# A six-layer stack of projections: from its second layer on, the rounded weight parts come by a casting transfer that GpSimd asks for

### What is the reference?

```python
DIM, DEPTH, HEADS, DIM_HEAD, WINDOW, INNER = 128, 6, 16, 64, 32, 1024
def attn_layer(x, Wqkv, qs, ksc, Wo):          # Wqkv: 128 x 3072, fp32
    qkv = x @ Wqkv
    q, k, v = jnp.split(qkv, 3, -1)            # each to 16 heads of 64
    q = l2norm(q) * qs; k = l2norm(k) * ksc
    q = q * cos * scale + rotate_half(q) * sin * scale
    k = k * cos / scale + rotate_half(k) * sin / scale
    out = local_attention(q, k, v)             # windows of 32 rows, each with the one before
    return out.reshape(b, n, INNER) @ Wo
def ffn_layer(x, g, bln, W1, b1, W2, b2):
    hg = layernorm(x) * g + bln; hg = hg @ W1 + b1
    a, gate = jnp.split(hg, 2, -1)
    return a * gelu(gate) @ W2 + b2
for i in range(DEPTH):
    x = attn_layer(shift_tokens(x), Wqkv[i], q_scale[i], k_scale[i], Wo[i]) + x
    x = ffn_layer(shift_tokens(x), ln_g[i], ln_b[i], W1[i], b1[i], W2[i], b2[i]) + x
```

### What was edited?

For layers from the second on (l >= HIGH_LOADS = 1) ScalarE no longer writes w_hi. GpSimd starts one transfer per layer from the fp32 weights in HBM into w_hi (fp32r); the transfer casts. For the second layer it is started after GpSimd's subtractions of the first; for the later ones it is a step (high) in the second unit of layer l, for layer l + 2. GpSimd's subtractions then wait for both transfers and no longer for ScalarE. The raw weights come by one transfer of whole rows in place of three, so the value columns are no longer regrouped in SBUF: the two value chunks are read by the matmuls as 64-column runs with a stride (columns_of), and the value matmuls wait for the last subtraction. All tables of slots are new; of them only the spacing, GpSimd's and SyncE's are shown.

```diff
--- before.py
+++ after.py
@@ -175,27 +175,29 @@
...
-LATE_SPACING = 87
...
-POOL_AT = (dict(cos0=40, cos1=11, add0=1, add1=29, cos2=66, add2=65, cos3=38, add3=57, lo0=132, lo1=21, lo2=52),
-           dict(cos0=61, cos1=98, add0=35, add1=42, cos2=49, add2=92, cos3=22, add3=18, lo0=39, lo1=34, lo2=32))
-SP_AT = (dict(st0=68, st1=4, pair0=0, pair1=40, w_proj=88, w_rest=29, out=249),
-         dict(st0=6, st1=0, pair0=100, pair1=67, w_proj=106, w_rest=67, out=195))
+LATE_SPACING = 203
...
+POOL_AT = (dict(cos0=26, cos1=33, add0=89, add1=8, cos2=65, add2=168, cos3=19, add3=171, lo0=134, lo1=46, lo2=173,
+                high=169),
+           dict(cos0=19, cos1=11, add0=0, add1=41, cos2=30, add2=90, cos3=73, add3=183, lo0=25, lo1=198, lo2=182,
+                high=82))
+SP_AT = (dict(st0=31, st1=28, pair0=125, pair1=51, w_proj=178, w_rest=226, out=444),
+         dict(st0=64, st1=63, pair0=215, pair1=122, w_proj=209, w_rest=131, out=299))
...
     "pe_s smax exp pe_pT pT pe_o att pe_oT oT pe_wo z_mid ln_xc ln_sq ln_var ln_sd hn pe_w1 gelu hh pe_w2 z_out "
     "final pe_out out_rows own_dve own_act "
     "ld_ident ld_x ld_first ld_rows ld_wmod0 ld_wmod0r ld_wmod1 ld_qkv0 ld_w0 ld_rf ld_const ld_gain ld_gate ld_in0 ld_in1 ld_out0 ld_out1 "
     "ld_proj ld_rest0 ld_rest1 v2_0 v2_1 st_v0 st_v1 st_out").split()
 
 N_W0 = 5
-N_PROJ = 3
 N_REST = 1 + 1 + NJ
 QK_EVACS = 4
 QK_CHUNKS = 4
 NCHUNK = 6
 SPLIT_ORDER = (0, 2, 1, 3, 4, 5)
+HIGH_LOADS = 1
 PAIR_DMAS = 4
 ZERO_KT = TC
 ZEROS = ZERO_KT + 2
@@ -402,6 +404,13 @@
 def split_number(l, i):
 
     return NCHUNK * l + SPLIT_ORDER.index(i) + 1
+
+
+def columns_of(w, i):
+
+    if i < 4:
+        return w[:, i, :]
+    return w[:, 4:6, :].rearrange("p n (hp r e) -> p r (n hp) e", r=2, e=DH)[:, i - 4, :, :]
 
 
 def half(h):
@@ -690,11 +699,11 @@
         def product(bank, i, first=False):
 
             x_hi, x_lo = k.x_parts[c][:, 0, :], k.x_parts[c][:, 1, :]
-            w_hi, w_lo = k.w_hi[par][:, i, :], k.w_lo[par][:, i, :]
+            w_hi, w_lo = columns_of(k.w_hi[par], i), columns_of(k.w_lo[par], i)
             if first:
                 pe.wait_ge(s["x_hi"], v + 1)
             if c == 0:
-                pe.wait_ge(s["w_lo"], split_number(l, i))
+                pe.wait_ge(s["w_lo"], split_number(l, i if i < 4 else NCHUNK - 1))
             pe.matmul(bank[:, :], x_hi, w_hi, start=True, stop=False)
             pe.matmul(bank[:, :], x_hi, w_lo, start=False, stop=False)
             if first:
@@ -935,11 +944,7 @@
 
         i = SPLIT_ORDER[m]
         if m == 0:
-            act.wait_ge(s["ld_proj"], 16 * N_PROJ * (l + 1))
-            if l >= 2:
-
-                act.wait_ge(s["pe_qk"], QK_CHUNKS * TC * (l - 1))
-                act.wait_ge(s["pe_v"], 2 * TC * (l - 1))
+            act.wait_ge(s["ld_proj"], 16 * (l + 1))
         act.activation(k.w_hi[l % 2][:, i, :], k.w_raw[:, i, :], ACT.Copy).then_inc(s["w_hi"], 1)
 
     def layer_norm(tag):
@@ -1093,7 +1098,7 @@
                 exp_ln()
 
         def high(j):
-            if l < DEPTH - 1:
+            if l + 1 < HIGH_LOADS:
                 split_high(l + 1, NCHUNK // TC * c + j)
 
         def square_state():
@@ -1584,12 +1589,26 @@
     def split_low(l, m):
 
         i = SPLIT_ORDER[m]
-        pool.wait_ge(s["w_hi"], NCHUNK * l + m + 1)
+        if l < HIGH_LOADS:
+            pool.wait_ge(s["w_hi"], NCHUNK * l + m + 1)
+        elif m == 0:
+            pool.wait_ge(s["ld_high"], 16 * (l - HIGH_LOADS + 1))
+            pool.wait_ge(s["ld_proj"], 16 * (l + 1))
         pool.tensor_tensor(k.w_lo[l % 2][:, i, :], k.w_raw[:, i, :], k.w_hi[l % 2][:, i, :], ALU.subtract)\
             .then_inc(s["w_lo"], 1)
 
+    def load_high(l):
+
+        if l >= 2:
+            pool.wait_ge(s["pe_qk"], QK_CHUNKS * TC * (l - 1))
+            pool.wait_ge(s["pe_v"], 2 * TC * (l - 1))
+        pool.dma_start(k.w_hi[l % 2][:, :, :].rearrange("p n e -> p (n e)"), k.a["L1_ffn_Wqkv"][l])\
+            .then_inc(s["ld_high"], 16)
+
     for m in range(NCHUNK):
         split_low(0, m)
+    for l in range(HIGH_LOADS, 2):
+        load_high(l)
 
 
     pool.wait_ge(s["ln_out_d"], TC)
@@ -1645,6 +1664,9 @@
         low(1)
         yield from t.to("lo2")
         low(2)
+        yield from t.to("high")
+        if c == 1 and l + 2 < DEPTH:
+            load_high(l + 2)
 
     interleave([(LATE_SPACING * v, unit(v)) for v in range(NU)])
 
@@ -1657,12 +1679,7 @@
         if l:
 
             sp.wait_ge(s["w_lo"], NCHUNK * l)
-        sp.dma_start(raw[:, 0:4, :].rearrange("p n e -> p (n e)"), w[:, 0:2 * INNER]).then_inc(s["ld_proj"], 16)
-
-        src = w[:, 2 * INNER:].rearrange("d (hp r e) -> d r hp e", r=2, e=DH)
-        for r in range(2):
-            sp.dma_start(raw[:, 4 + r, :].rearrange("d (hp e) -> d hp e", e=DH), src[:, r, :, :])\
-                .then_inc(s["ld_proj"], 16)
+        sp.dma_start(raw[:, :, :].rearrange("p n e -> p (n e)"), w[:, :]).then_inc(s["ld_proj"], 16)
 
```

More of the change, by code:

```diff
@@ L197 @@
-SP_AT = (dict(st0=68, st1=4, pair0=0, pair1=40, w_proj=88, w_rest=29, out=249),
-         dict(st0=6, st1=0, pair0=100, pair1=67, w_proj=106, w_rest=67, out=195))
+LATE_SPACING = 203
+PE_AT = (dict(qk0=6, qk1=0, v0=58, qk2=70, qk3=30, v1=55, tqk0=118, tqk1=81, tqk2=127, s0=92, tqk3=150, s1=198,
+              tp0=121, a0=280, tp1=251, a1=300, to0=279, to1=241, wo0=289, wo1=301, xc=326, var=335, up0=370,
+              up1=327, up2=329, down0=403, down1=363, down2=390, out=431),
+         dict(qk0=20, qk1=14, v0=13, qk2=49, qk3=94, v1=120, tqk0=34, tqk1=131, tqk2=147, s0=171, tqk3=142,
+              s1=206, tp0=160, a0=210, tp1=190, a1=266, to0=313, to1=260, wo0=298, wo1=274, xc=323, var=280,
+              up0=335, up1=325, up2=319, down0=383, down1=381, down2=327, out=281))
@@ new lines @@
+ACT_AT = (dict(raw0=5, raw1=34, sq0=63, v0=73, raw2=54, raw3=67, norm0=84, sq1=18, v1=92, norm1=98, hi0=52,
+               tqk0=79, tqk1=106, tqk2=119, hi1=9, tqk3=208, exp0=150, hi2=99, tp0=142, exp1=221, tp1=247, o0=270,
+               o1=289, lnsq=311, rstd=335, table=316, gelu0=326, gelu1=406, gelu2=387, out=482),
+          dict(raw0=13, raw1=9, sq0=21, v0=48, raw2=45, raw3=65, norm0=41, sq1=75, v1=107, norm1=76, hi0=123,
+               tqk0=77, tqk1=22, tqk2=168, hi1=171, tqk3=203, exp0=191, hi2=198, tp0=170, exp1=210, tp1=242,
+               o0=291, o1=230, lnsq=302, rstd=318, table=342, gelu0=398, gelu1=372, gelu2=351, out=462))
@@ new lines @@
+DVE_AT = (dict(sin0=61, sin1=2, ss0=21, sin2=78, sin3=17, nrm0=101, ss1=99, nrm1=123, nrm2=145, nrm3=158,
+               smax0=174, smax1=203, att0=256, att1=271, z_mid=313, hn=372, hh0=407, hh1=318, hh2=346, z_out=429),
+          dict(sin0=48, sin1=35, ss0=54, sin2=37, sin3=90, nrm0=97, ss1=92, nrm1=43, nrm2=135, nrm3=179, smax0=219,
+               smax1=249, att0=261, att1=265, z_mid=332, hn=353, hh0=377, hh1=281, hh2=352, z_out=385))
+POOL_AT = (dict(cos0=26, cos1=33, add0=89, add1=8, cos2=65, add2=168, cos3=19, add3=171, lo0=134, lo1=46, lo2=173,
+                high=169),
+           dict(cos0=19, cos1=11, add0=0, add1=41, cos2=30, add2=90, cos3=73, add3=183, lo0=25, lo1=198, lo2=182,
+                high=82))
@@ L208 @@
     "pe_spT spT pe_at1 x3 "
-    "zpad one_v zero_kv w_hi w_lo x_hi x_lo pe_qk raw sq sq_sum norm rot_cos rot_sin rot_add nrm pe_qkT qkT pe_v vn "
+    "zpad one_v zero_kv w_hi ld_high w_lo x_hi x_lo pe_qk raw sq sq_sum norm rot_cos rot_sin rot_add nrm pe_qkT qkT pe_v vn "
     "pe_s smax exp pe_pT pT pe_o att pe_oT oT pe_wo z_mid ln_xc ln_sq ln_var ln_sd hn pe_w1 gelu hh pe_w2 z_out "
```

### What did one profiled run look like?

The page is one execution under the profiler, slowest core; times in us unless marked ns, Lnnn a source line. Parts: engine busy times, 40 slices in busy tenths (PEclk is TensorE's granted clock), DMA queues, the critical chain, the costliest instruction groups (busy, mean ns, idle before and its releaser), DMA issues.

```text
span 342.8 us, 11593 instructions; the slowest of 8 cores (334.0 to 342.8 us)
## 1 busy us (share of the span) xinstructions
PE 296.7 (87%) x4797; PEld 249.3 (73%) x4797; DVE 226.4 (66%) x473; ACT 238.4 (70%) x470; POOL 198.4 (58%) x190
## 2 busy tenths in 40 slices
PE   8985899878969989798888979898888989888796
PEld 7864899767857777677676867777766776777695
DVE  2659311372874878787788868787796877787723
ACT  3032256432635898988989899888988999787725
POOL 2139022200795959687695959869595977739000
PEclk9999699998978999999999999999999999999999
DMA  5698970330150157543667257553475461412400
GB/s 135 123 180 274 278 207 3 92 94 0 47 126 2 65 126 218 144 155 89 165 156 202 86 137 200 154 160 92 107 213 132 135 156 36 116 29 74 116 4 15
DMA packets 37793, 41.50 MB, mean 121 GB/s; under 512 B 14873, under 2 KB 24942, under 8 KB 36974
## 3 DMA queue, kind: packets, MB, share of 16 engines
q1 hardware_dynamic: 37732, 40.77, 44.9%
q10 hardware_dynamic: 10, 0.00, 0.0%
HBM read 34.24 MB, written 6.52 MB: 119 GB/s over the span
## 4 chain that ended last, share of the span: by engine, by line
PE 48%; ACT 16%; issue 14%; DVE 11%; POOL 10%; DMA 1%; ACTq 0%; POOLq 0%; DVEq 0%
PE bank L803 6%; POOL rt L1612 5%; ACT L931 3%; PE bank L724 3%; POOL w_lo L1588 3%; PE pair L772 3%; PE bank L605 3%; PE bank L758 2%; PE bank L698 2%; PE bank L781 2%; PE pair L605 2%; PE pair L749 2%; DVE p L1446 2%; PE bank L702 2%; PE bank L699 2%
## 5 line engine op out<-in xcount | busy, mean ns | idle before, releaser
L1588 POOL TENSOR_TENSOR w_lo<-w_raw,w_hi 128x512 fp32r<-128x512 f32 x36 | 46.1, 1281 | 62.2 <-ACT w_hi L943 62.1
L1612 POOL TENSOR_TENSOR rt<-raw,rot 128x512 f32<-128x512 f32 x48 | 67.3, 1408 | 11.7 <-ACT raw L1027 11.0
L1618 POOL TENSOR_TENSOR rt<-rt,t 128x512 f32<-128x512 f32 x48 | 70.0, 1470 | 1.9
L1427 DVE SCALAR_TENSOR_TENSOR rt<-rn,rt 128x512 f32<-128x512 f32 x48 | 39.4, 820 | 4.2 <-POOL rt L1618 3.8
L1413 DVE TENSOR_TENSOR t<-bank,rot 128x512 f32<-128x512 f32 x48 | 31.9, 686 | 5.6 <-ACT raw L1027 5.4
L1027 ACT ACTIVATE raw<-bank 128x512 f32<-128x512 f32 x48 | 27.4, 603 | 8.0 <-PE bank L702 7.4
L698 PE MATMUL bank<-w_hi,x_parts 128*128 128x512 f32 x72 | 32.2, 447 | 0.0
L1420 DVE TENSOR_REDUCE rn<-sq 128x16 f32<-128x1024 f32 x24 | 29.1, 1212 | 2.0 <-ACT sq L1034 2.0
L724 PE MATMUL bank<-const,rt 128*128 128x128 f32 x192 | 27.6, 277 | 3.2 <-DVE rt L1427 3.2
L702 PE MATMUL bank<-w_hi,x_parts 128*128 128x512 f32 x72 | 28.4, 394 | 0.0
L699 PE MATMUL bank<-w_lo,x_parts 128*128 128x512 f32 x72 | 28.2, 392 | 0.0
(11 more groups left out here) (247 smaller groups left out, 661.7 us busy)
## 6 DMA issues: line engine op xcount, KB each, us to landing
v<-v_rows SPq DMA_DIRECT2D x36, 260.0 KB, 4.8
v_rows<-vn SPq DMA_DIRECT2D x24, 260.0 KB, 2.2
w_raw<-in_L_ffn_Wqkv_dram SPq DMA_DIRECT2D x6, 1024.0 KB, 5.5
w_raw<-in_L_ffn_Wqkv_dram SPq DMA_DIRECT2D x12, 256.0 KB, 6.7
wo<-in_L_ffn_Wo_dram SPq DMA_DIRECT2D x6, 512.0 KB
v<-v_rows SPq DMA_DIRECT2D x12, 195.0 KB, 3.5
w_in<-in_L_ffn_W_in_dram SPq DMA_DIRECT2D x2, 1024.0 KB, 15.8
w<-in_L_ffn_W_dram SPq DMA_DIRECT2D x6, 341.0 KB
```

What stands on the lines that cost most here:

```text
L1427: dve.scalar_tensor_tensor(out=x, in0=rn, scalar=MOST, in1=x, op0=ALU.min, op1=ALU.mult)\
L1588: pool.tensor_tensor(k.w_lo[l % 2][:, i, :], k.w_raw[:, i, :], k.w_hi[l % 2][:, i, :], ALU.subtract)\
L1612: pool.tensor_tensor(heads(k.rt[:, chunk(n)]), heads(k.raw[:, chunk(n)]), cosv, ALU.mult)\
L1618: pool.tensor_tensor(k.rt[:, chunk(n)], k.rt[:, chunk(n)], k.t2[:, chunk(n)], ALU.add)\
```

### What were the times without the change?

| | before |
|---|---|
| time, median of 3 runs | 352.85 us (350.14 to 356.59) |
| profiled execution, its own time | 344.05 us |
| its span, slowest core (core 0) | 342.8 us |
| spans of the 8 cores | 334.0 to 342.8 us |
| mean granted clock of TensorE, by core | 0.975 to 0.998 |
| TensorE matmul busy over the span | 296.7 us (87%) |
| ScalarE busy | 238.4 us (70%) |
| VectorE busy | 226.4 us (66%) |
| GpSimd busy | 198.4 us (58%) |
| transfers | 41.50 MB, mean 121 GB/s |

### What did the forecast say?

No engine alone was taken to set the 19.65 us unit, but hand-overs between nearly full TensorE and ScalarE; half the Copies' 1.86 us a unit was to be gained: 352.85 - 9 = 344 us, range 336 to 353.

### Did it help?

Change in run time: +6.8%.

| | before | changed |
|---|---|---|
| time, median | 351.5 us (345.49 to 356.59, 4 runs) | 373.69 us (370.87 to 379.09, 4 runs) |
| ratio | | 1.0683, 95% interval 1.0553 to 1.0812 |
| core 0 in the profiled execution | 342.8 us | 363.6 us |
| ScalarE busy, core 0 | 238.4 us | 223.2 us |
| VectorE busy, core 0 | 226.4 us | 236.2 us |

The change made the kernel 6.8% slower; 2.5% faster (344 us) was forecast. In some executions the cores of one die are granted a lower TensorE clock (near 0.90) and take longer: ratios with an interval leave such executions out, and a mean "over undisturbed cores" is that of the spans of all cores granted 0.94 or more in the runs of a kernel. Over undisturbed cores the changed kernel takes 364.4 us, and the kernel before, in the runs made beside the first four experiments, 340.2.

The account below looks back on a forecast made before the run.

Parts of the forecast that it names:

- No price for the new slot tables: In the layer stack, the sum counted Copies and the casting transfer, with no term for step order: 352.85 - 9 = 344 us.
- Half of the 1.86 us a unit taken off ScalarE was to reach the end: In the layer stack, removing 30 Copies was to save 0.9 us a unit, about 9 us over ten units.
- Equal busy shares: In the stack, 160 to 200 us, TensorE was busy 35.42 of 40 us and ScalarE 35.55, called equally full.
- The casting transfer was to cost little, as it has most of a unit to land in: In five layers, 1.5 MB more each, 7.9 MB in all, at DMA share 0.56; the subtraction should seldom wait.
- GpSimd was to bear the change easily: In the stack, GpSimd, busy 31 of 40 us, can bear five transfer issues of a microsecond or two.
- TensorE's work didn't change: In the stack, TensorE's work was to stay 17.4 us a unit, so a unit can't fall by more than 2.2 us.
- The strongest way named to the other side: In five layers, a slow casting transfer or delayed value transfers make subtractions late, some 2.5 us a layer: about 356 us.

Follow-up runs that it names:

- the first four experiments: Changed kernel with old order: 1.0174; with Copies back, no casting transfer: 1.0644; with small casting transfer: 1.0623; kernel before with one raw transfer: 1.0073.
- its control: Kernel before with a layer's raw weights in one transfer and value chunks read with a stride, nothing else changed: 348.12 us against 346.25, ratio 1.0073.

### Why was the prediction wrong?

The main cause of the 6.8% is the new step order, not the transfer. With the old tables of slots put back in the changed kernel and its transfer kept, it took 1.0174 of before (1.0132 to 1.0217) in place of 1.0683; over undisturbed cores (those granted a clock of 0.94 or more) 344.1 us in place of 364.4, where the kernel before takes 340.2. With the new order kept, the Copies back on ScalarE and no casting transfer, it took 1.0644 (1.0583 to 1.0704). The kernel before with only the one raw transfer took 1.0073.

The new order costs in two ways. Where no transfer disturbs, a layer (two units) takes 40.8 us at best, and 38.5 in the old order. And where the two weight transfers run, TensorE stands without instructions for longer: 13.8 us a core in all, with the old order and the same transfers 3.4.

1. *No price for the new slot tables: the step that failed.* The forecast summed the transfer and the Copies and gave the tables no term, though they move the steps of the stack on five engines. On core 0 they cost 3.4 us in the last layer with the Copies kept (42.2 us against 38.8; some of it can be the Copies' own, as their places in the new table were of no use to the changed kernel) and 2.3 us without them (40.8 against 38.5), where no transfer disturbs. How: TensorE reaches work whose input isn't there yet and has nothing else placed between. The product with W1 waits 1.3 us for LayerNorm (0.2 before), the transposes of the attention result 1.2 us (0.5 before), and as each engine takes its steps in the order of its program, a stall is passed on. Spoiling just three of TensorE's places in the kernel before made it 7.4% slower (372.75 us against 346.92). But restoring these three in the changed kernel gave back only 2 points (1.0477), as much as its stalls for instructions shrank, and none of the pace (40.8 us). With TensorE's whole old sequence among the new tables of the others the loss was still 6.8% (362.0 us against 339.1 over undisturbed cores), and a layer took 42.4 us. So the orders of the engines work as a matched set; which places of VectorE and ScalarE hold the rest stays open.

2. *Half of the 1.86 us a unit taken off ScalarE was to reach the end: mis-sized.* In the old order, with the Copies gone and no casting transfer in their place, a layer took 38.5 us against 39.1: 0.3 us a unit, not 0.9, some 3 us over ten units, not 9 (2 us by the spans). ScalarE was 89% busy, but so was TensorE. TensorE's waits for ScalarE and VectorE were nearly the same without the Copies: in 200 us 5.7 us for the keys (6.1 with them), 4.6 for LayerNorm's squares (4.6), 4.3 for the probabilities (4.0); only that for the gated product fell (2.3, from 4.7). Equal busy shares were read as "each sets half of the pace".

3. *The casting transfer was to cost little, as it has most of a unit to land in: wrong, by another way than the one named.* It did land in time: GpSimd's subtractions waited 0.0 us for it in 120 to 300 us, and the 260 KB loads of the values took 4.6 us in the median (4.8 before). The cost is that GpSimd's 1.5 MB start within 0.1 us of SyncE's 1.5 MB. For 12 us the transfer engines are 0.97 busy, and TensorE stalls 1.9 to 4.2 us in the midst of 64 like matmuls without a wait, with one more stall 13.4 us in all on core 0, where before there is no such stall. It lacks instructions: each of these stalls ends 1.3 to 1.7 us after a packet of the instruction queue has landed. That the weights hold these packets up is inferred. Behind such a stall the granted clock is 0.50, the 1.2 GHz level, for some microseconds (0.84 over 12 us). With the casting transfer cut to a sixth from the third layer on, the stalls fell to 8.5 us a core and the time over undisturbed cores from 364.4 to 359.9 us. In the old order the transfers cost 0.9 to 4.4 us a layer on core 0 (39.4 to 42.9 against 38.5), 5.5 us in all, which is why the change in the old order ends one point behind its control instead of ahead.

4. *GpSimd was to bear the change easily: right for the issues (0.59 us each), but beside the point.* GpSimd's instructions now fall more often beside VectorE's multiply of two operands in SBUF. That multiply takes 0.68 us when no GpSimd instruction on tensors runs at its start (all 208 such cases on the eight cores of four kernels), and anything up to 1.74 us on core 0 when one is already running; its 48 instances grew from 39.4 to 52.6 us. Both halves of the change have a part in it: 46.1 us in the old order with the transfers, 47.7 us in the new order with the Copies back, where GpSimd still waits for them. The timelines of VectorE and GpSimd, changed kernel, core 0:

```profile
269.72 0.68 DVE L1432 SCALAR_TENSOR_TENSOR rt<-rn,rt 128x512 f32<-128x512 f32 x1
...
271.63 1.67 DVE L1432 SCALAR_TENSOR_TENSOR rt<-rn,rt 128x512 f32<-128x512 f32 x1
```

```profile
269.83 1.69 POOL L1637 TENSOR_TENSOR rt<-rt,t 128x512 f32<-128x512 f32 x1
271.48 1.27 POOL L1631 TENSOR_TENSOR rt<-raw,rot 128x512 f32<-128x512 f32 x1
```

The first multiply starts 0.11 us before GpSimd's instruction and takes 0.68 us; there GpSimd's takes 1.69 us. The second starts while GpSimd's instruction runs (271.48 to 272.75) and ends 0.55 us after it, as if it did most of its work when that one was done. The Trainium skill, SBUF — State Buffer, section "Who interferes with whom", says that a VectorE instruction with two SBUF inputs contends with a GpSimd instruction that reads SBUF; this trace agrees. How much of it reached the end wasn't measured by itself.

What was right: TensorE's work didn't change (4797 matmuls in 296.7 and 300.9 us), and the casting transfer landed well within a unit. The strongest way named to the other side was the transfers' traffic, by late subtractions or values, at 356 us. That traffic did cost, but through TensorE's instructions, and most of the loss came from the order, which it didn't name.

The parts don't add up: order alone (with the Copies) 6.4%, transfer alone about 1%, both 6.8%. The transfer takes the Copies away, and in the new order these may be worth more than in the old (42.2 against 40.8 us in the last layer on core 0, but 42.4 against 42.0 in the median of the eight cores); the stalls for instructions take that back.

### What carries over to other kernels?

A change of the order in hand-interleaved queues is a change of its own, with a price of its own sign: measure it alone, and when you forecast, write the sequences of both orders out and look for a consumer placed right behind its producer on another engine. Three misplaced steps cost 7% here, and an order that is good among its old neighbours gave nothing back among new ones. Work taken off an engine is worth what the chain of waits gives back (0.3 of 1.86 us), not its share of busy time; and a transfer that lands in time can still cost, if it joins another one and fills the transfer engines while TensorE's instructions come through them.

### What was not expected of the hardware?

- TensorE stopped for up to 4.5 us (4.62 us in one run) inside a run of 64 matmuls without waits while two transfers of 1.5 MB were under way. With a single transfer of 1.5 MB such a stall can come too: 1.3 us in the kernel before with one raw transfer, up to 4.2 us on some cores in the new order with the Copies back.
- Each stall of TensorE of 0.8 us and more that is marked issue, 182 in all traces, ends 1.0 to 1.7 us after a 16 KiB packet of the instruction queue has landed. How long these stalls are hangs on the order of the steps too: with the same transfers 13.8 us a core in the new order, 3.4 with all old orders, 1.3 with only TensorE's old one.
- A transfer of 1.5 MB that casts and one that doesn't, started together, land after 13.0 and 11.5 us; in the kernel before the 1 MB part of the weights landed in 5.5 us.
- One VectorE instruction, of the same shape and operands each time, varies from 0.67 to 1.74 us; it never took more than 0.68 us unless a GpSimd instruction was already running at its start.
